# Attention block on eight cores: a new prologue order, norms by column blocks, an eighth tile added on VectorE in four sections, and another order in the tail

### Which function is being tuned?

```python
xn = group_norm(x, groups=8) * scale + bias          # x: (16, 256, 32, 32) f32, N = 1024 positions
q, k, v = wq @ xn + bq, wk @ xn + bk, wv @ xn + bv   # 256 x 256 weights, 8 heads of d = 32
attn = softmax(q^T k / sqrt(32), axis=-1)            # per image and head: 1024 x 1024
out = wo @ (attn applied to v) + bo
return x + out
```

### What does the change do?

Prologue: the second halves of x are loaded through ScalarE's queue, the weights wait until the first half of x has landed, and the head mask comes last. Idle-time products (6, 2 and 3 of 128x128) surround the `mean`, `var` and `bias` jobs; the `mean` job loses its second product, in exchange for one small VectorE subtraction. The weight splits move behind the gains; the `bias` job comes into the prologue, and v jobs 0 and 1 leave it for step 0, apart from half of one v job that is computed twice, once ahead of the bound. Norms: four 128-column products into four partition blocks replace one 512-column product, and the reduction on VectorE reads 128 columns. Sums: `vector_tiles` covers six tiles in sections 0, 3, 4 and 6 (five before), and four in the last section (three before). A drained v job is counted by ScalarE's own semaphore. GpSimd's second constant fill moves ahead of its `wo` split. In the tail the last sums come ahead of the last two value tiles, and the `out` job of half 0 comes into step 30.

```diff
+WHOLE = (0, 3, 4, 6)
 def vector_tiles(S):
-    return range(GPS_TILES, GPS_TILES + VEC_ADDED - 2 * (S == ALL_SECTIONS - 1))
+    return range(GPS_TILES, MB if S in WHOLE else MB - 2 if S == ALL_SECTIONS - 1 else MB - 1)
...
 PROLOGUE = [
-    (6, ("mean",)), (7, ("var",)), (0, ("q", 0, 0, 1)), (1, ("k", 0, 0, 1)), (6, ("norm", "q", 0, 0, 1)),
-    (2, ("k", 1, 0, 1)), (7, ("norm", "k", 0, 0, 1)), (3, ("q", 1, 0, 1)), (5, ("norm", "k", 1, 0, 1)),
-    (0, ("v", 0, 1)), (6, ("norm", "q", 1, 0, 1)), (4, ("v", 1, 1)), (7, ("bound", 0, 1)),
+    (6, ("mean",)), (7, ("var",)), (3, ("bias",)), (0, ("q", 0, 0, 1)), (1, ("k", 0, 0, 1)), (4, ("k", 1, 0, 1)),
+    (2, ("norm", "q", 0, 0, 1)), (5, ("q", 1, 0, 1)), (3, ("norm", "k", 0, 0, 1)), (2, ("norm", "k", 1, 0, 1)),
+    (3, ("norm", "q", 1, 0, 1)), (7, ("bound", 0, 1)),
 ]
...
+            for t in range(CT):
+                sp.dma_start(xs[:, 0, t, 0:HALF], x[0, P * t:P * t + P, 0:HALF]).then_inc(x_first[t][0], 16)
+            sp.wait_ge(x_first[CT - 1][0], 16)
             for n, w in (("q", wqT), ("k", wkT), ("v", wvT), ("o", woT)):
                 sp.dma_start(raw[n], w.rearrange("(t p) o -> p t o", p=P)).then_inc(w_loaded[n], 16)
...
+            pool.wait_ge(x_split, len(CHUNKS))
+            shift_rows_of(1)
             pool.wait_ge(bound_known, 1)
...
-                                pool.wait_ge(added_v, added(S - 2) + 1)
+                                pool.wait_ge(added_v, added(S - 1))
...
+                left = range(MB * S + vector_tiles(S)[-1] + 1, MB * (S + 1))
                 pe.wait_ge(added_v, added(S))
-                sums_of(bank, acc_v, True, False)
-                for T in range(MB * S + vector_tiles(S)[-1] + 1, MB * (S + 1)):
-                    ins = sums_of_tile(bank, T, False, T == MB * (S + 1) - 1)
+                ins = sums_of(bank, acc_v, True, not left)
+                for T in left:
+                    ins = sums_of_tile(bank, T, False, T == left[-1])
...
-                    ins = nc.tensor.matmul(bank[:, :], same_head[:, :], squares[:, (n - 1) % 2, :], start=True, stop=True)
+                    for i in range(BLOCKS):
+                        ins = nc.tensor.matmul(bank[D * i:D * i + D, 0:P], same_head[:, :],
+                                               squares[:, (n - 1) % 2, P * i:P * i + P], start=True, stop=True)
...
+            warm_up(MEAN_WARM)
             for p, (_, job) in enumerate(PROLOGUE):
-                if job[0] == "bound":
...
+                if job == ("bound", 0, 1):
+                    first_value_tile()
                 fill(Before, job, p)
+                if job == ("mean",):
+                    warm_up(VAR_WARM)
+                elif job == ("bias",):
+                    warm_up(GAIN_WARM)
...
-            values(last - 1)
             pe.wait_ge(o_normalized, S)
-            for T in range(MB * S + vector_tiles(S)[-1] + 1, last):
-                sums_of_tile(po[0], T, T == MB * S + vector_tiles(S)[-1] + 1, False)
+            sums_of_tile(po[0], last - 1, True, False)
             pe.wait_ge(added_v, added(S))
             sums_of(po[0], acc_v, False, False)
             sums_of_tile(po[0], last, False, True).then_inc(job_filled, 1)
+            values(last - 1)
             values(last)
-            pe.wait_ge(job_drained, STEP_JOBS)
-            for g in range(CT):
-                ins = out_terms(banks[0], 1, g, slice(0, HALF), SPLIT_TERMS)
-            ins.then_inc(job_filled, 1)
```

More of the change, by code:

```diff
@@ L45 @@
 RING = 5
-LAST_WARM = 6
+MEAN_WARM, VAR_WARM, GAIN_WARM = 6, 2, 3
 ROLES = P // D
@@ L49 @@
 MAX_TILES = HQ * MB
-GPS_TILES = 2
-VEC_ADDED, GPS_ADDED = 5, 2
+BLOCKS = HALF // P
+HEAD_COLUMNS = BLOCKS * HQ
+GPS_TILES, GPS_ADDED = 2, 2
+WHOLE = (0, 3, 4, 6)
 def vector_tiles(S):
-    return range(GPS_TILES, GPS_TILES + VEC_ADDED - 2 * (S == ALL_SECTIONS - 1))
+    return range(GPS_TILES, MB if S in WHOLE else MB - 2 if S == ALL_SECTIONS - 1 else MB - 1)
 def added(S):
-    return VEC_ADDED * S + len(vector_tiles(S))
-PARTS = [("q", 0), ("k", 0), ("k", 1), ("q", 1)]
+    return sum(len(vector_tiles(i)) for i in range(S + 1))
@@ L69, with parts @@
+def parts(G):
+    return [("q", 0), ("k", 0), ("k", 1), ("q", 1)] if G == 0 else [("q", 0), ("k", 1), ("k", 0), ("q", 1)]
 PROLOGUE = [
[3 rows of a table removed]
+    (6, ("mean",)), (7, ("var",)), (3, ("bias",)), (0, ("q", 0, 0, 1)), (1, ("k", 0, 0, 1)), (4, ("k", 1, 0, 1)),
+    (2, ("norm", "q", 0, 0, 1)), (5, ("q", 1, 0, 1)), (3, ("norm", "k", 0, 0, 1)), (2, ("norm", "k", 1, 0, 1)),
+    (3, ("norm", "q", 1, 0, 1)), (7, ("bound", 0, 1)),
+]
+PROLOGUE_DRAINS = [
+    ("mean",), ("var",), ("bias",), ("q", 0, 0, 1), ("k", 0, 0, 1), ("norm", "q", 0, 0, 1), ("norm", "k", 0, 0, 1),
+    ("norm", "k", 1, 0, 1), ("norm", "q", 1, 0, 1), ("bound", 0, 1), ("k", 1, 0, 1), ("q", 1, 0, 1),
@@ L73 @@
 ]
 FIRST_JOBS = [
[L76 to L80, removed]
@@ L81 @@
-    (21, 7, ("norm", "k", 0, 0, 1)), (23, 6, ("q", 1, 0, 1)), (23, 7, ("norm", "k", 1, 0, 1)), (25, 6, ("v", 0, 1)),
-    (25, 7, ("norm", "q", 1, 0, 1)), (26, 7, ("sums", 3)), (27, 6, ("v", 1, 1)), (27, 7, ("bound", 0, 1)),
-    (29, 6, ("v", 2, 1)), (31, 6, ("v", 3, 1)),
+    (0, 6, ("v", 0, 0)), (0, 7, ("v", 1, 0)), (1, 6, ("v", 2, 0)), (2, 7, ("v", 3, 0)), (3, 6, ("q", 0, 1, 0)),
+    (5, 6, ("k", 1, 1, 0)), (6, 7, ("norm", "q", 0, 1, 0)), (7, 6, ("k", 0, 1, 0)), (7, 7, ("mean",)),
+    (8, 7, ("norm", "k", 1, 1, 0)), (9, 6, ("q", 1, 1, 0)), (9, 7, ("var",)), (10, 7, ("sums", 1)),
@@ L84 @@
+    (11, 7, ("norm", "k", 0, 1, 0)), (12, 7, ("norm", "q", 1, 1, 0)), (13, 7, ("bound", 1, 0)),
[4 rows of a table added]
 ]
 SECOND_JOBS = [
-    (1, 6, ("q", 0, 1, 0)), (2, 7, ("sums", 0)), (3, 6, ("k", 0, 1, 0)), (3, 7, ("norm", "q", 0, 1, 0)),
-    (5, 6, ("k", 1, 1, 0)), (5, 7, ("norm", "k", 0, 1, 0)), (7, 6, ("q", 1, 1, 0)), (7, 7, ("norm", "k", 1, 1, 0)),
+    (1, 6, ("q", 0, 1, 0)), (2, 7, ("sums", 0)), (3, 6, ("k", 1, 1, 0)), (4, 7, ("norm", "q", 0, 1, 0)),
+    (5, 6, ("k", 0, 1, 0)), (6, 7, ("norm", "k", 1, 1, 0)), (7, 6, ("q", 1, 1, 0)), (8, 7, ("norm", "k", 0, 1, 0)),
@@ L88 @@
     (9, 6, ("out", 0, 0, 1)), (9, 7, ("norm", "q", 1, 1, 0)), (10, 7, ("sums", 1)), (11, 6, ("out", 1, 0, 1)),
     (11, 7, ("bound", 1, 0)), (13, 6, ("out", 0, 1, 1)), (15, 6, ("out", 1, 1, 1)), (18, 7, ("sums", 2)),
-    (26, 7, ("sums", 3)), (29, 6, ("out", 0, 0, 0)),
+    (26, 7, ("sums", 3)), (29, 6, ("out", 0, 0, 0)), (30, 7, ("out", 1, 0, 0)),
 ]
@@ L95, with drains @@
 STATS_STEPS, AGGREGATE_STEP, RSTD_STEP, GAINS_STEP, X_STEPS = (3, 4, 5, 6), 7, 11, 12, (13, 14, 15, 16)
+BOUND_LINKS = 6
 DECISIONS = [{15: (1, 0), 29: (0, 1)}, {13: (1, 0)}]
+LAST_RESIDUALS = [[], [("out", t, 0, 0) for t in range(CT)]]
+def drains(jobs):
+    return [j for j in jobs if j[0] != "v"]
 class Body:
@@ L106, in __init__ @@
         self.base = len(PROLOGUE) + sum(len(JOBS[i]) for i in range(b))
+        self.drained_base = len(PROLOGUE_DRAINS) + sum(len(drains(j for _, _, j in JOBS[i])) for i in range(b))
     def at(self, step):
@@ L111, in until @@
     def until(self, step):
-        return self.base + len([s for s, _, _ in self.jobs if s <= step])
+        return self.drained_base + len(drains(j for s, _, j in self.jobs if s <= step))
     def short(self, step):
@@ L119, in number, with drained @@
         return self.base + [j for _, _, j in self.jobs].index(job) + 1
+    def drained(self, job):
+        return self.drained_base + drains(j for _, _, j in self.jobs).index(job) + 1
 class Before:
@@ L129, in number, with drained @@
         return [j for _, j in PROLOGUE].index(job) + 1
+    @staticmethod
+    def drained(job):
+        return PROLOGUE_DRAINS.index(job) + 1
 BODIES = [Body(b) for b in range(B)]
 STEP_JOBS = len(PROLOGUE) + sum(len(bd.jobs) for bd in BODIES)
-LAST_SUMS, LATE_OUT, LAST_OUT = STEP_JOBS + 1, STEP_JOBS + 2, [STEP_JOBS + 3 + t for t in range(CT)]
-BANK = [bank for bank, _ in PROLOGUE] + [bank for bd in BODIES for _, bank, _ in bd.jobs]
-FREED = [max((j + 1 for j in range(i) if BANK[j] == BANK[i]), default=0) for i in range(STEP_JOBS)]
+STEP_DRAINS = BODIES[-1].until(STEPS)
+LAST_SUMS, LAST_OUT = STEP_JOBS + 1, [STEP_JOBS + 2 + t for t in range(CT)]
+LAST_SUMS_DRAINED, LAST_OUT_DRAINED = STEP_DRAINS + 1, [STEP_DRAINS + 2 + t for t in range(CT)]
+ORDER = [(bank, Before, job) for bank, job in PROLOGUE] + [(bank, bd, job) for bd in BODIES for _, bank, job in bd.jobs]
+BANK = [bank for bank, _, _ in ORDER]
+FORMER = [max((j for j in range(i) if BANK[j] == BANK[i]), default=None) for i in range(STEP_JOBS)]
 def sums_number(S):
@@ L150, in values_number, with last_drain, values_until @@
     return MB // 2 * b + i + 1
+def last_drain(bank):
+    return max(Before.drained(job) for i, job in PROLOGUE if i == bank)
+def values_until(bd, step):
+    return MB // 2 * bd.b + len([j for s, _, j in bd.jobs if s <= step and j[0] == "v"])
 def group_number(bd, g, nxt):
@@ L157, in part_number, with buffer_before @@
```

(66 more changed lines are left out.)

194 lines of the change are left out of this document (100 added, 94 removed), and 4 rows, old and new, of the table FIRST_JOBS.

### What does the profiler show before the change?

How to read it: one execution, slowest core, us unless ns; L and a number is a source line. 1 busy time by engine, 2 the same in 40 slices (tenths; PEclk the granted TensorE clock), 3 DMA queues, 4 the chain that set the end, 5 groups by cost and what they waited for, 6 DMA issues and landing times.

```text
span 238.8 us, 3310 instructions; the slowest of 8 cores (235.9 to 238.8 us)
## 1 busy us (share of the span) xinstructions
PE 211.0 (88%) x1210; PEld 108.1 (45%) x1216; DVE 169.0 (71%) x209; ACT 166.7 (70%) x182; POOL 58.2 (24%) x30
## 2 busy tenths in 40 slices
PE   0029959999899699999999999999999999999993
PEld 0026747654434144554565555445544333335362
DVE  1476720499459997999689817997899289659362
ACT  2065638779669958898868787988477879967500
POOL 8410059600164008000700070006100610250000
PEclk9999988999999979999999999999999999999999
DMA  4801970033330002343100021423010200000004
GB/s 77 275 11 61 360 285 0 0 134 133 132 134 1 0 3 95 114 144 112 66 3 1 3 99 58 151 106 119 3 62 29 88 0 1 0 3 0 3 0 176
DMA packets 10260, 18.17 MB, mean 76 GB/s; under 512 B 1152, under 2 KB 2304, under 8 KB 10240
## 3 DMA queue, kind: packets, MB, share of 16 engines
q1 hardware_dynamic: 9952, 17.83, 20.8%
q10 hardware_dynamic: 288, 0.07, 0.2%
HBM read 3.22 MB, written 2.10 MB: 22 GB/s over the span
## 4 chain that ended last, share of the span: by engine, by line
PE 33%; DVE 19%; issue 7%; ACT 4%; DVEq 1%; ACTq 0%
DVE acc_v L656 14%; PE po L868 10%; PE st L855 10%; PE pj L763 4%; PE pj L720 4%; ACT probs L451 3%; PE po L763 1%; PE pj L797 1%; DVE norms L623 1%; PE pj L913 1%; DVE part_l L607 1%; PE st L913 1%; DVE xs L594 1%; DVE scratch L571 1%; DVE scratch L576 1%
## 5 line engine op out<-in xcount | busy, mean ns | idle before, releaser
L451 ACT ACTIVATE probs<-st,neg_bound 128x1024 f32<-128x1024 f32 x128 | 135.8, 1116 | 36.6 <-PE st L855 31.3
L855 PE MATMUL st<-qs,ks 128*128 128x512 f32 x252 | 79.6, 431 | 3.6 <-issue 2.3
L656 DVE TENSOR_TENSOR acc_v<-acc_v,probs 128x2048 f32<-128x2048 f32 x30 | 68.6, 2288 | 1.7
L350 POOL TENSOR_TENSOR acc_g<-probs 128x1024 f32<-128x1024 f32 x16 | 38.5, 2426 | 125.8 <-ACT probs L451 125.7
L868 PE MATMUL po<-probs,v 128*32 128x512 f32 x512 | 64.9, 611 | 0.0
L855 PEld LDWEIGHTS st<-qs,ks 128*128 128x128 f32 x252 | 42.7, 191 | 46.4 <-ACT probs L451 29.0
L868 PEld LDWEIGHTS po<-probs,v 128*32 128x32 f32 x512 | 12.6, 109 | 29.0 <-issue 28.4
L656 DVE TENSOR_TENSOR acc_v<-acc_g,probs 128x2048 f32<-128x2048 f32 x8 | 18.3, 2284 | 1.3 <-POOL acc_g L350 1.3
L571 DVE STREAM_TRANSPOSE scratch<-pj 128x512 f32<-128x512 f32 x7 | 5.0, 717 | 17.9 <-PE pj L763 17.9
L607 DVE SCALAR_TENSOR_TENSOR part_l<-pj,vec,part_h 128x512 fp32r<-128x512 f32 x12 | 8.9, 745 | 7.1 <-ACT part_h L374 7.1
L833 PE MATMUL pj<-mv,deviation 128*128 128x2 f32 x4 | 0.9, 304 | 13.7 <-DVE same_head L663 12.7
(11 more groups left out here) (147 smaller groups left out, 226.0 us busy)
## 6 DMA issues: line engine op xcount, KB each, us to landing
qs<-part_h SPq DMA_DIRECT2D x16, 256.0 KB, 2.5
ks<-part_h SPq DMA_DIRECT2D x12, 256.0 KB, 2.6
qs<-part_l SPq DMA_DIRECT2D x8, 256.0 KB, 2.6
ks<-part_l SPq DMA_DIRECT2D x6, 256.0 KB, 2.3
out<-xs SPq DMA_DIRECT2D x3, 512.0 KB, 2.8
xs<-x SPq DMA_DIRECT2D x4, 256.0 KB, 9.1
ks<-oh SPq DMA_DIRECT2D x4, 256.0 KB, 2.5
xs<-x SPq DMA_DIRECT2D x1, 1024.0 KB, 6.1
```

Source lines behind the costliest of these rows:

```text
L350: nc.gpsimd.tensor_tensor(acc_g[:, hs, :], probs[:, (T - 1) % RING, hs, :], probs[:, T % RING, hs, :], ALU.add).then_inc(added_g, 1)
L451: nc.scalar.activation(probs[:, T % RING, 2 * h:2 * h + 2, :], st[h][:, :, :], ACT.Exp, bias=neg_bound[:, g:g + 1], scale=SCALE).then_inc( ...
L656: nc.vector.tensor_tensor(acc_v[:, :, :], before[:, :, :], probs[:, T % RING, :, :], ALU.add).then_inc(added_v, 1)
L855: ins = nc.tensor.matmul(st[e][:, j, :], ks[:, g, 2 * e + j, P * m:P * m + P], qs[:, g, 2 * e + j, HALF * h:HALF * h + HALF], start=True, ...
```

### How fast was the old version?

| | us |
|---|---|
| median of three runs | 239.97 |
| the profiled execution's own time | 240.64 |
| its span on the slowest core (core 2) | 238.8 |
| PE / DVE / ACT busy in the span | 211.0 / 169.0 / 166.7 |
| statistics of x end | 12.20 |
| x's rounding (first normalised x) starts | 16.74 |
| `neg_bound` known | 32.49 |
| last exponential of the loop ends | 224.57 |

### What happened to the run time?

The edit saved 3.7% of the run time.

The changed kernel takes 0.9632 of the time of the kernel before (95% interval 0.9562 to 0.9703), so 231.5 us against 240.33 us: 8.8 us less.

A forecast was written before the change was run, and what follows sets the result against it. After a serial chain to the first exponential, TensorE was taken as busy almost throughout, with stretches set by VectorE's adds. 6.0 - 2.1 + 1.0 + 1.5 + 1.0 + 1.8 = 9.2 us off 239.97 gives 230.8, 8 in 10 between 226.0 and 236.0.

The forecast's parts named there:

- Prologue: Ahead of the loop: first exponential near 28.3 us instead of 34.28, 6 us earlier, from three parts of about 2 us.
- Normalised x 2 us sooner: Start of the kernel: with x loaded ahead of weights and small mask, the normalised x comes about 2 us sooner.
- counter-case: Whole kernel: extra adds make VectorE the limit (9.2 us lost), delayed weights hold q and k products; 247.5 us, slower 0.04.
- Warm products give back 2: Ahead of the loop: first q and k products run warm instead of cold, two jobs of three pairs giving about 2 us.
- Shorter norms and no v jobs give 2: Ahead of the first exponential: shorter norms and two v jobs out of the way give another 2 us.
- v jobs and bias: Loop: two v jobs, less the half done ahead, cost 2.1 us; the bias job leaving gains 1.0.
- Eighth adds: Loop, four sections: one tile's sums each move from TensorE (3.4 us saved) to VectorE adds of 2.30 us; 1.5 us counted.
- Norms: Loop: twelve norm reductions on VectorE, about 0.5 us saved each, ease VectorE's stretches, and their products shrink; 1.0 us gained.
- Tail: End of kernel: one tile less to sum and sums ahead of values let VectorE start about 1.8 us sooner.

### Why was the prediction right in the sum and wrong in its terms?

The forecast was 230.8 us in a range of 226.0 to 236.0, 9.2 us less than before. Measured: 8.8 us less, ratio 0.9632. The total came out by luck: the gain ahead of the loop (before the first exponential) was forecast at 6.0 us and was 1.4, and everything behind that point was forecast at 3.2 and was 7.4. The times of parts below are means over the eight cores of one profiled execution of each kernel; the loop reaches from the first exponential to the last one's end.

**The main cause** is in the loop: sums of four tiles went from TensorE to VectorE, which had been waiting for them, and VectorE's norm reductions became shorter. With the eighth tile's adds undone the kernel took 3.8 us more (loop 190.7 us where the changed kernel has 187.8), with the old norm products and reductions 3.3 more (loop 191.1). The tail's edits together are worth 2.2 us net (with all of them undone the kernel took that much more), and the loop starts 1.4 us sooner. By the parts of the profiled executions that is 2.9 + 3.3 + 2.1 + 1.4, less 0.9 lost to everything that had no run of its own: 8.8 us.

**Prologue: predicted 6.0, measured 1.4 (mean of the cores; 3.0 between the two slowest).** This step failed: each of its three parts had a gain in it that something else in the change took back.
- "Normalised x 2 us sooner": 1.1 on the mean. The statistics did get their data sooner (7.29 us instead of 10.17 on the slowest core), and the gains (the factors that normalise x) were ready at 12.99 on the mean instead of 15.15, so 2.2 us sooner. But ScalarE rounds all four weights ahead of x, and the weights had been held back: x's rounding, which began with the gains before, now began on every core where the last weight's rounding ended, 1.1 us behind the gains. The forecast named the delayed weights in its counter-case and charged nothing for them in its sum.
- "Warm products give back 2": the twelve pairs of q and k products took 8.8 us before and 7.5 after, and still began slow: 1.20, 1.05, 1.05 us on core 3. They also began later behind x's rounding, 2.5 us instead of 1.0, since the bias product (waiting for the last weight until 13.75) and three idle-time products came ahead; that took the gain back. Leaving all idle-time products out changed nothing measurable in the kernel's time: the first exponential came 0.8 us sooner, the loop was 1.1 us longer. The timeline of the changed kernel, core 3:

```profile
13.73 0.63 ACT L452 ACTIVATE woh<-probs 128x512 fp32r<-128x512 f32 x1
14.27 2.91 ACT L446 ACTIVATE xh<-xs,gn 128x512 fp32r<-128x512 f32 x4
...
13.75 1.87 PE L919 MATMUL st<-vec,probs 128*128 128x1 f32 x8 [2.80 <-DMA probs<-woT]
15.48 1.63 PE L952 MATMUL st<-group_mean 128*128 128x128 f32 x6
16.76 0.77 PE L877 MATMUL st<-xh,wqh 128*128 128x512 f32 x1
```

- "Shorter norms and no v jobs give 2": the interval from x's rounding to the bound on the scores went from 15.1 to 15.4 us. I took the half v job (half of one job that computes values, done ahead of the bound) to be free; it stands ahead of the bound's product and waits for the split of v's weights. With it moved behind the bound the interval was 13.6 us, so it costs 1.8. Taking out that, the 1.5 us by which the q products began later and the 1.3 they took less, about 1.7 us are left as the gain of this part, close to the 2; that is an estimate by difference. Changed kernel, core 3:

```profile
26.27 0.19 DVE L580 TENSOR_TENSOR by_head<-head_sb,norm 128x32 f32<-128x32 f32 x1
26.38 0.68 DVE L574 TENSOR_TENSOR wvl<-probs,wvh 128x512 fp32r<-128x512 f32 x1
27.14 0.50 PEld L781 LDWEIGHTS pj<-wvh,xh 128*128 128x128 f32 x2 [1.57 <-issue]
...
28.58 0.47 PE L906 MATMUL pj<-by_head,ones 128*128 128x32 f32 x2
```

The bound's operand is there at 26.46, its product runs at 28.58. Moving the half job behind the bound brought the first exponential 1.4 us sooner and still didn't help: the loop got 1.8 us longer. Every core then entered it at a granted clock of 0.50 to 0.70 and took 189.4 to 189.9 us, as the two cores of the changed kernel do that enter it at 0.50 (189.4), while the six that enter it at 1.00 take 187.1 to 187.6. The last 0.6 us of the 1.4 gained lie between the bound and the first exponential (1.94 us before, 1.35 after); no run tests where they come from.

**v jobs and bias: predicted 1.1 lost, not tested.** The loop fell by 3.0 us in all; undoing norms and eighth adds costs it 3.3 and 2.9, and the work that came from the tail cost it 2.3. That leaves 0.9 us lost to everything else: the v jobs and the bias job, but also the other order and places of the k and norm jobs and the separate count of drained v jobs. It fits the forecast, but as a difference of four measured loops it doesn't show it: taken on the cores that begin the loop at 1.00 alone, undoing norms and eighth adds costs 2.9 and 3.2.

**Eighth adds: predicted 1.5, measured 3.8 (2.9 by the loops).** This term was mis-sized. The TensorE saving was counted at 3.4 us and is 4.2 by its busy rows. I halved it because VectorE's adds form the chain in parts of sections 4 and 6. But the sums fall due at the start of the section behind, where VectorE was waiting for TensorE (20.8 us of such waits without the eighth tile's adds, 14.5 with them), and the adds fill that wait. Of the times between VectorE's first adds of consecutive sections (counted from 0) only the one from section 6, the last to get an eighth add, to section 7 grew, by 0.3 us; those from sections 0 and 3 fell by 1.0 and 0.9.

**Norms: predicted 1.0, measured 3.3.** The mechanism held, the size was off. I had 0.5 us a reduction; 0.40 was measured (685 ns to 283), 4.8 us over twelve, and the products are 1.8 us shorter too. The forecast let 1.0 us of its 6.0 reach the time and gave no reason for that share; the runs show 3.3. Part of this is chance: with the old norms four cores instead of two began the loop at a low clock, and between cores of the same start the difference is 2.7 to 2.9 us. A second effect I did not see: before, TensorE paused while VectorE was full, and on five of eight cores its clock fell soon after. The kernel before, core 2, first TensorE's timeline, then its windows:

```profile
83.87 1.16 PE L855 MATMUL st<-qs,ks 128*128 128x512 f32 x4 [2.10 <-issue]
```

```profile
80.00:84.00 4.00, 1.86 (x11) 0.62 (x12) 3.86 (x9) 3.40 (x4) 0.00 (x0) 1.00 0.00 0
84.00:88.00 4.00, 4.00 (x20) 1.05 (x20) 3.97 (x4) 2.82 (x3) 0.00 (x0) 0.68 0.02 4
```

VectorE is full (3.86 of 4 us) and TensorE waits with 1.86 busy; in the next window its granted clock is 0.68, a mix of both levels. The page "TensorE: Matmul & The Clock Gate" of the Trainium skill, section "HAM oscillation — how this bites in real kernels", describes a kernel in which a wait between batches of products makes the next batch start at half clock. The waits it tells of are longer than this one. Here the fall came behind a pause of 2.0 to 2.1 us on five of eight cores; in the changed kernel the pause is 1.6 us, and one of eight falls; with the old norms put back into it, the pause is 2.0 us and seven of eight fall. But the price is small. The core of the changed kernel with this stretch takes 187.6 us for the loop, the others with the same start 187.1 to 187.3; with the old norms, the one core without it takes 190.0 us, and the three with the same start and the stretch 190.0 to 190.4. So most of the gain is the shorter work itself, not the clock; VectorE's share and TensorE's are not separated.

**Tail: predicted 1.8, measured 2.2.** The size was near, the reasoning not complete. Behind the last exponential 4.4 us vanished, not 1.8: VectorE's last transpose starts 1.19 us behind it, not 3.87, and the way from there to the last residuals is 4.46 us, not 6.33, since no idle-time products and no output job delay the final terms. Of this 2.3 us went into the loop, with the output job and one more add. The order of sums and values is the smaller part: with it alone put back the last transpose starts 0.76 us later and the part behind the last exponential is 0.5 us longer. That the net gain is near the forecast is luck in part, a larger gain less a price that the forecast didn't have.

### What carries over to other kernels?

Cost a change in the engine that waits at that point, not in the one that is busiest on average: four adds of 2.3 us on VectorE made the kernel 3.8 us faster, because two thirds of their time filled waits for TensorE's sums, and each replaced a sum of 0.86 us. Ahead of a serial chain ask of each "filler" what it waits for itself: the bound's operand was ready at 26.46 us, and its product ran at 28.58, behind half a v job that had waited for its weights. And when a tail shrinks by moving work into a saturated loop, measure the loop as well: here half of 4.4 us came back there. Compare cores that ran at the same clock: a loop that starts at 0.50 on two cores of one kernel and on four of another differs in the mean for that reason alone.

### What did the runs show of the hardware?

- Work that delays the start of a loop can pay by the clock: the half v job ahead of the bound delayed the first exponential by 1.4 us and shortened the loop by 1.8, with six of eight cores at the granted clock 1.00 at the loop's start instead of none.
- Idle-time products with gaps paid about what they cost. With 11 of them between 6.2 and 17.1 us the q and k products still began slow on all eight cores, with 1.20 us for the first pair and 1.05 for the second on six of them. Without them 10 of the 24 products took over 0.6 us on the mean instead of 6, and seven cores instead of two began the loop at a low clock, but the first q product followed x's rounding 1.3 us sooner.
- The price of a stretch at 0.50 was not the same everywhere: about 2 us for the 5.6 us at the start of the changed kernel's loop, but 0.3 to 0.5 us for the 6.8 us from 72.0 to 78.8 on its core 6, where VectorE is busy 3.90 of 4 us.
- The record of the clock has to be read against the durations: in the kernel before, the window from 17.7 to 23 us on core 2 is recorded at 1.00, while its pairs of products took 1.05 us, as long as those recorded at 0.50 in the changed kernel and not the 0.63 of later ones. The first change of clock on this core's record comes at 24.0 us.
- Four products of 128 columns in four 32-wide column blocks took 0.24 us together; one of 512 columns took 0.39. "TensorEngine Tiling (Array Packing)" of the Trainium skill, section "Key Properties", says that such tiles can load and multiply in parallel. The trace agrees: the four start within 0.01 us of each other (22.578 to 22.588 us on core 3 of the changed kernel), and each takes 0.22 to 0.23 us.
